# Four reorderings in a vision tower's per-image pipeline: row store, router ordering, next-pass normalisation, router chunks

## Chip, cores and metric

One core of one Trainium2 chip. The metric is the device time of one execution in microseconds. A core has TensorE (PE), VectorE (DVE), ScalarE (ACT) and GpSimd (POOL), and SyncE (SP), which here only issues DMAs.

## What is computed

Eight images (112 x 112 x 64) become 3136 tokens of 192 numbers each and pass through two layers. Everything is float32.

```
h = conv3x3_stride2(x) + b                      # 8 x 3136 x 192
h = h + chan_attention(layernorm(h))            # 8 heads; 24 x 24 weights from q^T k over all tokens
h = h + ffn(layernorm(h))                       # tokens 6..: gelu(x fc1 + b) fc2 + b; tokens 0..5: gated class experts
h = h + decayed_linear_attention(layernorm(h))  # u, gates, rope(q), rope(k), running sums of k v^T
h = h + switch_moe(layernorm(h))                # 16 experts, at most 64 tokens of an image in each
...
expert_idx = argmax(softmax(normed @ w_router)); priority = cumsum(onehot(expert_idx), axis=1)
keep = onehot * (priority <= 64)
out = x + router_prob * where(routed, expert_out, normed)
```

## The kernel before

An image is 28 chunks of 112 tokens, worked on as 7 quads of 4 chunks. Each engine runs its own instruction list in order, and they meet only at semaphores; nothing is scheduled by a planner. The order is the order in which the code is written, per engine.

Per image a `front` and a `back` run. `front` has three passes over the quads:

- mixing (`stage_c` on PE, `mixed` on DVE): the channel attention has been folded into one 192 x 192 matrix, `mix`. PE turns (transposes) the normalised quad `xh`, ACT copies it to `xT`, PE multiplies it by `mix`, DVE adds the result to `hc` and takes its mean and variance.
- feed-forward (`fc1_of`, `fc2_of` on PE, `gelus` on ACT, `fed` on DVE): fc1 writes PSUM banks 2 to 5 in six pieces, ACT's Gelu empties them, fc2 writes banks 6 and 7, DVE adds to `h`. The class tokens' experts (`class_turned`, `class_hidden`, `class_out`) stand between quads.
- sums (`stage_f` on PE, `ug_to_sbuf` on ACT, `s_of` on DVE): u and gates, with running sums.

`back` is the second attention (`stage_h`): `rope`, `scores`, `new_state`, `outputs`. The next image's convolution is woven into it, and the router's work for quad i-2 as well (`routed_pair` on DVE normalises one pair of chunks, `router_turn` turns them).

The routing of an image that `back` has finished (called `after` or `now`) is completed within `front` of the next image. `last_turned` and `last_logits` handle its last quad; `route_choice` and `route_prob` choose the expert; PE's `route_sums` makes running counts in banks 4 and 5; DVE's `route_order` (L1740 to L1745) turns them into `prio`; `route_places` finds the slot; `picks` and PE's `fill` scatter token numbers into `slots`. PE waits for `prio` (`ordered`) after two pieces of `fc1_of(1)`, since the next two pieces write banks 4 and 5.

Each quad of the finished image also leaves in two ways. SP stores the raw rows, `keep_rows` (h to `rows`), and the residual result, `store` (ob to `out`). `fed(i)` on DVE makes that result (`unrouted`, L1596), then waits until the raw rows of quad i have landed, since it overwrites `h` (L1575). SP also loads the class experts' second weights in two pieces of 1440 KB (`load_piece`).

DVE normalises quad 0 of the feed-forward in `first_normal` and quad 0 of the sums pass in `second_normal`, both before the statistics of that pass's last quad. ACT takes square roots for them in `deviations`: `sd0` for the first chunks, `sd` for the rest.

Of the kernel before, what the change touches and what calls it, by code (L numbers as in the profile page):

```python
# [30 lines left out]
NC = L // T  # L31
# [76 lines left out]
def build_tower(nc, xin, packed, out, rows, wi, wo_e, nb=B):  # L108
    where, total = pack_columns()
    ctx = ExitStack()  # L110
    with ctx:
# [244 lines left out]
        def _(sp):  # L356
# [54 lines left out]
            with sp.Fori(0, nb - 1) as b:  # L411
                with sp.Fori(0, NQ) as i:
                    load(b + 1, i)
                kept(b)
                load_piece(0)
                kept_and_stored(b, 0, 3)
                sp.wait_ge(pE.sem, pE.value(b + 1, "out0"))
                load_piece(1)
                kept_and_stored(b, 3, NQ)
# [20 lines left out]
        def _(pe):  # L440
# [153 lines left out]
            def front(b, after=None):  # L594
# [91 lines left out]

                def fc2_of(i):
                    g = b * NQ + i
                    pe.wait_ge(S["gelu_done"], FT * g + FT)
                    for p in range(2):  # L690

                        pe.wait_ge(S["h2_ready"], 2 * g + p + 1)
                        if p == 0:
                            pe.wait_ge(S["h1_ready"], 2 * NQ * b + 2 * NQ + 2)
                        for j in range(2):
                            for k in range(FT):
                                m = mm(PS[0:T, 6 + p, j * D:(j + 1) * D], hid[:, k, 2 * p + j, :], fc2[:, k, :],  # L697
                                       start=k == 0, stop=k == FT - 1)
                        m.then_inc(S["patches_done"], 1)
# [25 lines left out]
                def filled(i):  # L725
                    if after is not None:
                        fill(after, i)

                turn_next(-1)
                if after is not None:  # L730
                    pe.wait_ge(S["h1_ready"], 2 * NQ * b + 2 * NQ + 2)
                    hold(pe)
                    last_turned(after)
                fc1_of(0)
                if after is not None:
# [34 lines left out]
                filled(NQ - 1)  # L770
                fc2_of(NQ - 1)


                def stage_f(i, more):
# [9 lines left out]
                    for c in range(4):  # L784
# [5 lines left out]

                pipelined(pe, lambda: [turn(b * (TPASS * NQ) + 2 * NQ, p) for p in range(2)],
                          lambda i: stage_f(i, True), lambda i: stage_f(i, False))
# [300 lines left out]
        def _(act):  # L1093
# [84 lines left out]
            def front(b, after=None):  # L1178
# [41 lines left out]
                xt_out(b * (TPASS * NQ) + NQ)  # L1220
                if after is not None:
                    last_turned(after)
                act.wait_ge(dC.sem, dC.value(b * NQ + NQ - 1, "keep"))
                deviations(1, aR2, slice(4, NC), "sd")

                def gelus(i):
                    g = b * NQ + i
                    act.wait_ge(S["patches_done"], 2 * g + 2)
                    for f in range(FT):
                        act.wait_ge(S["fc1_done"], FT * g + f + 1)  # L1230
                        A(hid[:, f, :, :].rearrange("p c t -> p (c t)"), PS[:, 2 + f % 4, 0:4 * T], ACT.Gelu,  # L1231
                          bias=w("fc1_b")[:, f:f + 1]).then_inc(S["gelu_done"], 1)
# [8 lines left out]

                gelus(0)
                if after is not None:
# [29 lines left out]
                act.wait_ge(dR3.sem, dR3.value(b, "agg"))  # L1273
                deviations(2, aR3, slice(0, 4), "sd0")
                xt_out(b * (TPASS * NQ) + 2 * NQ)
                act.wait_ge(dD.sem, dD.value(b * NQ + NQ - 1, "keep"))
                deviations(2, aR3, slice(4, NC), "sd")

# [215 lines left out]
        def _(dve):  # L1494
# [267 lines left out]
            def front(b, after=None):  # L1762
# [25 lines left out]
                def first_normal():  # L1788

                    dve.wait_ge(S["h1_ready"], 2 * NQ * b + 2 * NQ + 2)  # L1790
                    dve.wait_ge(aR2.sem, aR2.value(b, "sd0"))
                    dR2.mark(nc.vector.reciprocal(rs[1][:, 0:4], rs[1][:, 0:4]), "rstd0")
                    settle(dR2, b, "rstd0")
                    dE.mark(cp(cres[:, :], h_class), "h")
                    dE.mark(ts(xc[:, :], h_class, mv[1][0:NCLS, 0, 0:1], rs[1][0:NCLS, 0:1], ALU.subtract, ALU.mult),
                            "xc")
                    next_quad(-1)

                for i in range(NQ):
                    mixed(i, first_normal if i == NQ - 1 else lambda: None)  # L1800
                    if after is not None and i == 1:
# [11 lines left out]
                def patches(b, after):  # L1813
# [3 lines left out]

                    def fed(i, amid=lambda: None):
                        g = b * NQ + i
                        if after is not None:  # L1820
                            unrouted(after, i)
                            dve.wait_ge(S["rows_written"], 16 * (after * NQ + i) + 32)
                        for p in range(2):
                            dve.wait_ge(S["bias_in"], 2 * NQ * b + NQ + i + 1)
                            dve.wait_ge(S["patches_done"], 2 * g + p + 3)
                            add_pair(i, p, 6 + p, x=hc).then_inc(S["h2_ready"], 1)
                            if p == 0 and after is not None and 0 < i < NQ - 1:
                                slots_sum(after)
                                picks(after, i)
                        dve.wait_ge(S["h2_ready"], 2 * g + 4)  # L1830
                        amid()
                        stats(dD, g, i, 2)
# [7 lines left out]
                    if after is not None:  # L1840
# [5 lines left out]
                        hold(dve)  # L1846
                    fed(0)
                    if after is not None:
                        route_order(after)
                    next_quad(1)  # L1850
                    if after is not None:
                        route_places(after)
                        picks(after, 0)
                    fed(1)
# [73 lines left out]
                    def second_normal():  # L1928

                        dve.wait_ge(aR3.sem, aR3.value(b, "sd0"))  # L1930
                        dR3.mark(nc.vector.reciprocal(rs[2][:, 0:4], rs[2][:, 0:4]), "rstd0")
                        settle(dR3, b, "rstd0")
                        normalise(b * (TPASS * NQ) + 2 * NQ, 0, 2)

                    fed(NQ - 1, second_normal)
                    if after is not None:
                        dve.wait_ge(S["slots_done"], 4 * (NQ * after + NQ - 1) + 8)
                        slots_sum(after)
                    dve.wait_ge(aR3.sem, aR3.value(b, "sd"))
                    dR3.mark(nc.vector.reciprocal(rs[2][:, 4:NC], rs[2][:, 4:NC]), "rstd")  # L1940
                    settle(dR3, b, "rstd")
# [23 lines left out]

                two_ahead(lambda i: normalise(b * (TPASS * NQ) + 2 * NQ + i, i, 2), s_of, first=1)


            def back(b, more):
# [129 lines left out]
                def stage_h(i, first=False, last=False, behind=False):  # L2099
# [4 lines left out]
                    for c in range(3):  # L2104
                        rope(i, c)
                        if behind and c < 2:
                            routed_pair(i - 2, c)
                    squares_summed(i, 0)
                    if not first:
                        variance(i - 1, 1)  # L2110
                    rope(i, 3)
                    norms(i, 0)
                    if not first:
                        deviation(i - 1, 1)
# [9 lines left out]
                    if more:  # L2124
                        conv_measured(i, first)
                    weigh(i, 0, last)
                    masked(i, 2)
# [406 lines left out]
```

## Time and profile before

| | |
|---|---|
| median of 3 runs | 5200.15 us (5186.81 to 5204.80) |
| the profiled execution's own time | 5217.67 us |
| its span | 5215.9 us |
| PE busy | 88% |
| DVE, ACT, POOL busy | 55%, 37%, 30% |
| mean granted TensorE clock | 0.931 of full |
| DMA | 32 GB/s over the span |

An image takes about 600 us; eight of them are followed by the experts, about 400 us that the change does not touch. Busy shares are averages. What counts is where PE sits idle and for whom.

### The profile page before, as it was taken

The page shows a single profiled execution, that of the slowest core. Times are in us where ns is not written, and L with a number is a line of the kernel's source. Part 1 is how long each engine was busy: PE and PEld are TensorE (multiplying, and loading weights), DVE is VectorE, ACT ScalarE, POOL GpSimd, SP SyncE. Part 2 cuts the span into 40 slices and gives each one's busy share as a digit, 9 for nine tenths or more (in the row PEclk, how much of TensorE's full clock was granted, in tenths as well). Part 3 has the DMA queues.
Part 4 walks back from the last instruction along what each step waited for, and adds up shares of the span by engine and source line. Part 5 has one row for each costly group of instructions (what it writes and reads, how often), then busy time and mean ns, then how long its engine had stood idle before and what let it go on. Part 6 is the DMA issues. An engine that isn't in the chain of part 4 may idle for free.

```text
span 5215.9 us, 144229 instructions
## 1 busy us (share of the span) xinstructions
PE 4603.9 (88%) x54006; PEld 3790.7 (73%) x54006; DVE 2893.3 (55%) x8045; ACT 1918.1 (37%) x4338; POOL 1554.6 (30%) x2206
## 2 busy tenths in 40 slices
PE   6989989898889989899898989899898988888698
PEld 6678867777677876788677776778677876676475
DVE  4346654566545664566546664566555665566432
ACT  2333443344423443244433443344433443344211
POOL 0123321333223321233223322233223331244344
PEclk8999979899999989899999989999899989899799
DMA  4000001000110002000010001000010001000233
GB/s 146 21 9 29 18 21 50 24 24 9 48 32 24 22 3 61 27 28 10 28 43 29 27 1 55 27 29 16 26 45 29 25 3 53 27 2 1 77 103 88
DMA packets 124744, 174.43 MB, mean 33 GB/s; under 512 B 6565, under 2 KB 116258, under 8 KB 122018
## 3 DMA queue, kind: packets, MB, share of 16 engines
q1 hardware_dynamic: 117794, 155.18, 9.7%
q0 software_dynamic: 6528, 13.51, 0.9%
q8 instruction: 278, 4.55, 0.3%
q14 instruction: 144, 1.18, 0.1%
HBM read 123.45 MB, written 45.23 MB: 32 GB/s over the span
## 4 chain that ended last, share of the span: by engine, by line
PE 58%; issue 22%; DVE 9%; POOL 7%; DMA 2%; ACT 2%; POOLq 0%; DVEq 0%; SPq 0%; ACTq 0%
PE PS L679 9%; PE PS L697 7%; PE PS L460 6%; PE PS L484 5%; PE PS L1067 3%; PE PS L951 3%; PE PS L901 3%; PE PS L933 2%; PE PS L1077 2%; PE PS L452 2%; POOL U L2337 2%; POOL qk L2298 2%; PE PS L836 2%; POOL U L2341 2%; PE PS L786 1%
## 5 line engine op out<-in xcount | busy, mean ns | idle before, releaser
L679 PE MATMUL PS<-xT,W 96*128 96x448 f32 x1344 | 551.0, 566 | 81.1 <-DVE U L1745 74.7
L679 PEld LDWEIGHTS PS<-xT,W 96*128 96x128 f32 x1344 | 265.0, 201 | 333.2 <-issue 318.9
L2058 DVE TENSOR_TENSOR U<-PS,cq 112x384 f32<-112x384 f32 x448 | 184.0, 452 | 566.6 <-PE PS L951 566.6
L484 PE MATMUL PS<-W,xs 128*112 128x192 f32 x2240 | 436.2, 348 | 44.3 <-issue 17.3
L697 PE MATMUL PS<-W,U 128*112 128x192 f32 x2688 | 449.7, 327 | 0.7 <-ACT U L1231 0.7
L1231 ACT ACTIVATE U<-PS,W 128x448 f32<-128x448 f32 x336 | 210.3, 634 | 618.4 <-PE PS L679 618.1
L697 PEld LDWEIGHTS PS<-W,U 128*112 128x112 f32 x2688 | 434.0, 177 | 3.5 <-ACT U L1231 1.8
L2047 DVE TENSOR_TENSOR U<-PS,W 112x336 f32<-112x336 f32 x896 | 392.6, 500 | 73.5 <-PE PS L901 64.1
L484 PEld LDWEIGHTS PS<-W,xs 128*112 128x112 f32 x2240 | 381.8, 188 | 65.5 <-DVE hc L2062 26.0
L460 PE MATMUL PS<-W,xT 96*112 96x216 f32 (+1 forms) x1792 | 380.1, 359 | 22.5 <-ACT xT L1375 21.4
L2259 POOL TENSOR_TENSOR U<-h,W 112x384 f32<-112x384 f32 x112 | 115.1, 1031 | 875.3 <-DVE U L1596 705.1
L1108 ACT ACTIVATE xT<-PS 96x448 f32<-96x448 f32 x448 | 230.5, 537 | 394.9 <-PE PS L452 393.1
L2298 POOL TENSOR_TENSOR qk<-U 112x384 f32<-112x384 f32 x224 | 227.0, 1013 | 465.1 <-DVE U L2024 464.6
L825 PE MATMUL PS<-W,xT 96*112 96x384 f32 x896 | 347.6, 512 | 15.2 <-ACT xT L1108 7.5
L460 PEld LDWEIGHTS PS<-W,xT 96*112 96x112 f32 x1792 | 311.4, 187 | 48.6 <-ACT xT L1375 34.4
L2253 POOL TENSOR_TENSOR hc<-hc,W 112x768 f32 x112 | 205.4, 1834 | 446.5 <-ACT xh L1189 343.4
L2337 POOL TENSOR_TENSOR U<-U 112x192 f32<-112x192 f32 x224 | 128.6, 596 | 673.6 <-DVE hc L2062 529.3
L1360 ACT ACTIVATE state<-PS 32x144 f32<-32x144 f32 x864 | 242.4, 281 | 185.8 <-PE PS L912 178.4
L452 PE MATMUL PS<-W,xh 112*96 112x112 f32 x1792 | 257.7, 275 | 49.1 <-DVE xh L1554 42.1
L901 PE MATMUL PS<-U 32*112 32x112 f32 x5376 | 251.3, 283 | 51.3 <-DVE U L2024 34.1
L951 PE MATMUL PS<-U 112*32 112x48 f32 (+1 forms) x21504 | 281.4, 209 | 2.5 <-issue 2.5
L933 PE MATMUL PS<-state,U 128*112 128x192 f32 x1344 | 270.8, 339 | 9.1 <-DVE U L2058 8.5
(296 smaller groups left out, 9078.9 us busy)
## 6 DMA issues: line engine op xcount, KB each, us to landing
xs<-xin SPq DMA_DIRECT2D x112, 560.0 KB, 4.0
U<-packed SPq DMA_DIRECT2D x16, 1440.0 KB, 7.0
rows<-h SPq DMA_DIRECT2D x56, 343.0 KB
out<-U SPq DMA_DIRECT2D x56, 336.0 KB, 2.9
W<-wi SPq DMA_DIRECT2D x16, 576.0 KB, 4.7
hc<-wo_e SPq DMA_DIRECT2D x16, 576.0 KB, 5.6
W<-packed SPq DMA_DIRECT2D x1, 5472.0 KB, 15.5
W<-packed SPq DMA_DIRECT2D x1, 3840.0 KB, 14.1
```

Of the source, the lines that this page charges most:

```text
L452: t = tr(PS[0:DH, first + p, (2 * k + j) * T:(2 * k + j + 1) * T], xh[:, 2 * p + j, k * DH:(k + 1) * DH], ident[0:T, 0:T])
L460: m = mm(PS[0:T, bk, j * n:(j + 1) * n], x[:, k, 2 * p + j, :], weight[:, k, at:at + n], start=k == 0, stop=k == 1)
L484: m = mm(o, xs[:, p, plane, (2 * j + row) * OUTW:(2 * j + row + 2) * OUTW], conv_w[:, tap, :], start=tap == 0, stop=tap == TAPS - 1, skip_ ...
L679: m = mm(PS[:, 2 + f % 4, 0:4 * T], halves["fc1"][:, k, f * 128:(f + 1) * 128], xT[:, k, :, :].rearrange("p c t -> p (c t)"), start=k == 0 ...
L697: m = mm(PS[0:T, 6 + p, j * D:(j + 1) * D], hid[:, k, 2 * p + j, :], fc2[:, k, :], start=k == 0, stop=k == FT - 1)
L825: m = mm(bank(2 + c, T, 2 * D), xT[:, k, c, :], halves["wqkv"][:, k, 0:2 * D], start=k == 0, stop=k == 1)
L901: m = mm(PS[0:T, 2 + j, k * T:(k + 1) * T], kT[lanes, k, :], qT[lanes, c % 3, k, :], start=True, stop=True)
L933: mm(PS[0:T, k // 2, (k % 2) * 12 * HD:(k % 2 + 1) * 12 * HD], qT[:, c % 3, k, :], state[:, c % 2, k, :, :].rearrange("p j d -> p (j d)"), ...
L951: m = mm(PS[at:to, n // 8, (n % 8) * 3 * HD:(n % 8 + 1) * 3 * HD], att[:, c % 2, k, j, at:to], v3[:, c, n, :, :].rearrange("p j d -> p (j ...
L1360: m = A(state[lanes, (c + 1) % 2, :, j, :], PS[lanes, 7, 0:9 * HD].rearrange("p (k d) -> p k d", k=3), ACT.Copy)
L2047: tt(att[:, c % 2, :, j, :], bank(2 + j, T, 3 * T).rearrange("p (k t) -> p k t", k=3), spread(tri, 1, 3), ALU.mult).then_inc(S["s_out"], 1)
L2298: tt(qk[:, c, :, 0:HD], rope1[:, c, :, :], rope2[:, c, :, :], ALU.add).then_inc(S["qk_ready"], 1)
```

## The change

Four groups of edits, none of which alters what is computed.

1. SP issues the row store of quad 0 ahead of `load_piece(0)`. DVE does `route_order`, `next_quad(1)` and `route_places` ahead of `fed(0)`; `picks(0)` stays behind it.
2. `first_normal` moves from `mixed(6)` to `mixed(5)`; PE's `last_turned` and its wait for the mixing results move into `fc1_of(0)`, behind its second piece; ACT's `last_turned` moves into `gelus(0)` likewise.
3. `second_normal` runs in `fed(6)` ahead of the additions; PE turns quad 0 of the sums pass between the halves of `fc2_of(6)`; quad 1 is normalised ahead of the last statistics. `sd0` covers 24 chunks instead of 4, behind the statistics of quad 5.
4. In `stage_h`, DVE's `routed_pair` calls move from behind `rope(i, 0)` and `rope(i, 1)` to behind `norms(i, 0)` and ahead of `weigh(i, 0)`.

```
@@ sync
                 kept(b)
+                keep_rows(b, 0)
                 load_piece(0)
-                kept_and_stored(b, 0, 3)
+                store(b, 0)
+                kept_and_stored(b, 1, 3)
@@ tensor, fc2_of(i, amid) and the feed-forward
                         if p == 0:
                             pe.wait_ge(S["h1_ready"], 2 * NQ * b + 2 * NQ + 2)
+                        else:
+                            amid()
...
-                if after is not None:
-                    pe.wait_ge(S["h1_ready"], 2 * NQ * b + 2 * NQ + 2)
-                    hold(pe)
-                    last_turned(after)
-                fc1_of(0)
+                fc1_of(0, results_added)
...
-                fc2_of(NQ - 1)
+                fc2_of(NQ - 1, lambda: [turn(b * (TPASS * NQ) + 2 * NQ, p) for p in range(2)])
...
-                pipelined(pe, lambda: [turn(b * (TPASS * NQ) + 2 * NQ, p) for p in range(2)],
+                pipelined(pe, lambda: hold(pe),
@@ scalar
-                if after is not None:
-                    last_turned(after)
...
                     for f in range(FT):
+                        if f == 2:
+                            amid()
...
-                deviations(2, aR3, slice(0, 4), "sd0")
+                act.wait_ge(dD.sem, dD.value(b * NQ + NQ - 2, "keep"))
+                deviations(2, aR3, slice(0, NC - 4), "sd0")
@@ vector
-                    mixed(i, first_normal if i == NQ - 1 else lambda: None)
+                    mixed(i, first_normal if i == NQ - 2 else lambda: None)
...
                             dve.wait_ge(S["rows_written"], 16 * (after * NQ + i) + 32)
+                        amid()
...
                         dve.wait_ge(S["h2_ready"], 2 * g + 4)
-                        amid()
+                        behind()
                         stats(dD, g, i, 2)
...
-                    fed(0)
-                    if after is not None:
                         route_order(after)
                     next_quad(1)
                     if after is not None:
                         route_places(after)
+                    fed(0)
+                    if after is not None:
                         picks(after, 0)
...
-                    fed(NQ - 1, second_normal)
-                    if after is not None:
-                        dve.wait_ge(S["slots_done"], 4 * (NQ * after + NQ - 1) + 8)
-                        slots_sum(after)
+                    fed(NQ - 1, second_normal, lambda: normalise(b * (TPASS * NQ) + 2 * NQ + 1, 1, 2))
...
-                two_ahead(lambda i: normalise(b * (TPASS * NQ) + 2 * NQ + i, i, 2), s_of, first=1)
+                two_ahead(lambda i: normalise(b * (TPASS * NQ) + 2 * NQ + i, i, 2), s_of, first=2)
...
                     for c in range(3):
                         rope(i, c)
-                        if behind and c < 2:
-                            routed_pair(i - 2, c)
...
                     norms(i, 0)
+                    if behind:
+                        routed_pair(i - 2, 0)
...
+                    if behind:
+                        routed_pair(i - 2, 1)
                     weigh(i, 0, last)
```

VectorE, behind the router's probabilities (`keepp`, the copy to h), before. The rows are instructions in program order without times; a scalar_tensor_tensor with W and PS is the scan of `route_order`.

```order
L1735 COPY h<-prob 112x28
...
L1596 SCALAR_TENSOR_TENSOR U<-U,prs,xg 112x192 x2
...
L1575 TENSOR_TENSOR h<-hc,PS 112x2x192
L1562 BN_STATS bns<-h 112x6 x4
...
L1571 COPY mv<-bnv 112x8
L1740 SCALAR_TENSOR_TENSOR U<-W,PS 112x448
...
L1743 TENSOR_TENSOR U<-U,PS 112x448
...
L1745 TENSOR_TENSOR U<-U,PS 112x448
```

The same place in the changed kernel, whose lines are numbered seven higher here:

```order
L1742 COPY h<-prob 112x28
L1507 REGISTER_ALU
L1747 SCALAR_TENSOR_TENSOR U<-W,PS 112x448
L1507 REGISTER_ALU
L1750 TENSOR_TENSOR U<-U,PS 112x448
L1507 REGISTER_ALU
L1752 TENSOR_TENSOR U<-U,PS 112x448
...
L1603 SCALAR_TENSOR_TENSOR U<-U,prs,xg 112x192 x2
...
L1582 TENSOR_TENSOR h<-hc,PS 112x2x192
```

The three instructions of the ordering now stand directly behind the copy; the residual results, the wait for the landed rows, the additions and the statistics follow it.

TensorE, from the last quad of the feed-forward (fc2, L697) to the first product of the sums pass (L460), before:

```order
L697 MATMUL PS<-W,U 112x192 x24
L448 ISA
L452 MATMUL PS<-W,xh 96x112 x4
L448 REGISTER_ALU
L452 MATMUL PS<-W,xh 96x112 x4
L339 UNCONDITIONAL_BRANCH
```

and in the changed kernel:

```order
L701 MATMUL PS<-W,U 112x192 x12
L450 ISA
L454 MATMUL PS<-W,xh 96x112 x4
L450 REGISTER_ALU
L454 MATMUL PS<-W,xh 96x112 x4
L701 MATMUL PS<-W,U 112x192 x12
L339 UNCONDITIONAL_BRANCH
```

The eight turns moved from behind fc2 to its middle.

## Rows read from the trace of the kernel before

**Rows 1.** The page's first part: busy time, share of the span, instructions.

```profile
PE 4603.9 (88%) x54006; PEld 3790.7 (73%) x54006; DVE 2893.3 (55%) x8045; ACT 1918.1 (37%) x4338; POOL 1554.6 (30%) x2206
```

**Rows 2.** Waits, whole span: engine, line, waited for: us in total, times, longest.

```profile
PE PS L679 <- DVE U L1745: 74.7, 7, 10.8
...
PE PS L452 <- DVE xh L1554: 42.1, 22, 2.2
...
PE PS L901 <- DVE U L2024: 34.1, 49, 1.1
```

**Rows 3.** Timeline of PE around fc1 of quad 1: start us, us, [idle before <-releaser].

```profile
753.86 3.17 PE L679 MATMUL PS<-xT,W 96*128 96x448 f32 x8
767.52 9.56 PE L679 MATMUL PS<-xT,W 96*128 96x448 f32 x16 [10.49 <-DVE U L1745]
...
778.30 3.63 PE L638 MATMUL PS<-W,xcT 96*32 96x512 f32 x32 [0.27 <-ACT xcT L1250]
...
791.47 6.20 PE L679 MATMUL PS<-xT,W 96*128 96x448 f32 x16
...
4350.86 8.19 PE L679 MATMUL PS<-xT,W 96*128 96x448 f32 x16 [10.49 <-DVE U L1745]
```

**Rows 4.** Timeline of DVE, from the residual results to the picks of quad 0.

```profile
753.87 2.15 DVE L1596 SCALAR_TENSOR_TENSOR U<-U,prs,xg 112x192 f32<-112x192 f32 x4 [0.53 <-DVE h L1735]
761.92 1.02 DVE L1575 TENSOR_TENSOR h<-hc,PS 112x384 f32<-112x384 f32 x2 [5.90 <-DMA rows<-h]
...
764.99 1.08 DVE L1740 TENSOR_TENSOR_SCAN U<-W,PS 112x448 f32<-112x448 f32 x1
...
766.76 0.62 DVE L1745 TENSOR_TENSOR U<-U,PS 112x448 f32<-112x448 f32 x1
...
771.83 1.12 DVE L1583 TENSOR_SCALAR U<-W,posx 112x128 f32<-112x128 f32 x4 [0.28 <-DVE posx L1759]
```

**Rows 5.** Timeline of SP's queue: issues of the piece and of quad 0's rows.

```profile
753.58 0.34 SPq L374 DMA_DIRECT2D U<-packed  x1
754.55 0.38 SPq L382 DMA_DIRECT2D rows<-h  x1
```

**Rows 6.** Timelines of ACT, DVE and PE, from mixing to feed-forward, images 1 and 2.

```profile
721.07 0.28 ACT L1215 ACTIVATE rs<-mv,W 112x4 f32<-112x4 f32 x1
...
724.33 1.02 DVE L1575 TENSOR_TENSOR hc<-hc,PS 112x384 f32<-112x384 f32 x2
...
726.86 1.70 PE L452 MATMUL PS<-W,xh 112*96 112x112 f32 x8 [2.23 <-DVE xh L1554]
...
729.85 12.57 PE L679 MATMUL PS<-xT,W 96*128 96x448 f32 x24
...
1329.62 9.67 PE L679 MATMUL PS<-xT,W 96*128 96x448 f32 x24
```

**Rows 7.** Timelines of ACT and PE, from feed-forward to sums, image 1.

```profile
883.73 0.30 ACT L1215 ACTIVATE rs<-mv,W 112x4 f32<-112x4 f32 x1
...
890.65 1.14 PE L452 MATMUL PS<-W,xh 112*96 112x112 f32 x8 [1.88 <-DVE xh L1554]
...
901.55 0.49 PE L788 MATMUL PS<-U,W 112*112 112x192 f32 x2
```

**Rows 8.** Stretches: us, busy (x) of PE, PEld, DVE, ACT, POOL, granted clock, DMA.

```profile
767.50:774.90 7.40, 7.38 (x11) 3.58 (x12) 4.91 (x13) 1.27 (x2) 0.00 (x0) 0.55 0.00 0
...
1486.00:1497.60 11.60, 7.88 (x50) 6.98 (x50) 7.75 (x26) 3.32 (x7) 2.68 (x5) 1.00 0.10 34
```

**Rows 9.** Timelines of DVE and PE in one quad of the second attention.

```profile
1151.49 1.34 DVE L1688 TENSOR_SCALAR xh<-h,mv,rs 112x192 f32 x2
...
1156.19 0.86 PE L901 MATMUL PS<-U 32*112 32x112 f32 x24 [1.05 <-DVE U L2024]
...
1158.01 0.30 DVE L2081 RECIPROCAL ost<-ost 112x24 f32<-112x24 f32 x1 [1.28 <-ACT ost L1370]
```

**Rows 10.** Timeline of PE in the second attention, the looped quads' first pass.

```profile
1085.71 0.71 PE L912 MATMUL PS<-U,qk 112*32 112x48 f32 x24 [3.13 <-issue]
```

More of the change, by code:

```diff
@@ L685, in turn_next, with fc2_of @@
                         turn(b * (TPASS * NQ) + NQ + i + 1, p)
-                def fc2_of(i):
+                def fc2_of(i, amid=lambda: None):
                     g = b * NQ + i
@@ L727, in filled, with results_added @@
                         fill(after, i)
-                turn_next(-1)
-                if after is not None:
-                    pe.wait_ge(S["h1_ready"], 2 * NQ * b + 2 * NQ + 2)
-                    hold(pe)
-                    last_turned(after)
-                fc1_of(0)
+                def results_added():
+                    if after is not None:
+                        pe.wait_ge(S["h1_ready"], 2 * NQ * b + 2 * NQ + 2)
+                        hold(pe)
+                        last_turned(after)
+                turn_next(-1)
+                fc1_of(0, results_added)
                 if after is not None:
@@ L1220, in front, with gelus @@
                 xt_out(b * (TPASS * NQ) + NQ)
-                if after is not None:
-                    last_turned(after)
                 act.wait_ge(dC.sem, dC.value(b * NQ + NQ - 1, "keep"))
                 deviations(1, aR2, slice(4, NC), "sd")
-                def gelus(i):
+                def gelus(i, amid=lambda: None):
                     g = b * NQ + i
@@ L1240, in left @@
                         residual(after, i)
-                gelus(0)
+                gelus(0, (lambda: last_turned(after)) if after is not None else (lambda: None))
                 if after is not None:
@@ L1273, in front @@
                 act.wait_ge(dR3.sem, dR3.value(b, "agg"))
-                deviations(2, aR3, slice(0, 4), "sd0")
+                act.wait_ge(dD.sem, dD.value(b * NQ + NQ - 2, "keep"))
+                deviations(2, aR3, slice(0, NC - 4), "sd0")
                 xt_out(b * (TPASS * NQ) + 2 * NQ)
                 act.wait_ge(dD.sem, dD.value(b * NQ + NQ - 1, "keep"))
-                deviations(2, aR3, slice(4, NC), "sd")
+                deviations(2, aR3, slice(NC - 4, NC), "sd")
                 def ug_to_sbuf(i, more):
@@ L1788, in first_normal @@
                 def first_normal():
-                    dve.wait_ge(S["h1_ready"], 2 * NQ * b + 2 * NQ + 2)
                     dve.wait_ge(aR2.sem, aR2.value(b, "sd0"))
@@ L1816, in next_quad, with fed @@
                         normalise(b * (TPASS * NQ) + NQ + i + 1, i + 1, 1, x=hc)
-                    def fed(i, amid=lambda: None):
+                    def fed(i, amid=lambda: None, behind=lambda: None):
                         g = b * NQ + i
@@ L1826, in fed @@
                             add_pair(i, p, 6 + p, x=hc).then_inc(S["h2_ready"], 1)
-                            if p == 0 and after is not None and 0 < i < NQ - 1:
+                            if p == 0 and after is not None and i > 0:
                                 slots_sum(after)
-                                picks(after, i)
+                                if i < NQ - 1:
+                                    picks(after, i)
                         dve.wait_ge(S["h2_ready"], 2 * g + 4)
-                        amid()
+                        behind()
                         stats(dD, g, i, 2)
@@ L1852, in patches @@
                         route_places(after)
+                    fed(0)
+                    if after is not None:
                         picks(after, 0)
@@ L1930, in second_normal @@
                         dve.wait_ge(aR3.sem, aR3.value(b, "sd0"))
-                        dR3.mark(nc.vector.reciprocal(rs[2][:, 0:4], rs[2][:, 0:4]), "rstd0")
+                        dR3.mark(nc.vector.reciprocal(rs[2][:, 0:NC - 4], rs[2][:, 0:NC - 4]), "rstd0")
                         settle(dR3, b, "rstd0")
                         normalise(b * (TPASS * NQ) + 2 * NQ, 0, 2)
-                    fed(NQ - 1, second_normal)
-                    if after is not None:
-                        dve.wait_ge(S["slots_done"], 4 * (NQ * after + NQ - 1) + 8)
-                        slots_sum(after)
+                    fed(NQ - 1, second_normal, lambda: normalise(b * (TPASS * NQ) + 2 * NQ + 1, 1, 2))
                     dve.wait_ge(aR3.sem, aR3.value(b, "sd"))
-                    dR3.mark(nc.vector.reciprocal(rs[2][:, 4:NC], rs[2][:, 4:NC]), "rstd")
+                    dR3.mark(nc.vector.reciprocal(rs[2][:, NC - 4:NC], rs[2][:, NC - 4:NC]), "rstd")
                     settle(dR3, b, "rstd")
```

## The prediction

> **What bounds the kernel now.** I read the page's busy shares first: PE 88%, DVE 55%, nothing else near [rows 1]. PE sets the end, so a gain is PE idle time or PE time at the lower clock. Then the waits of PE, longest in total [rows 2]. Three concern this change. PE's fc1 waits 74.7 us for the router's ordering (L1745), 7 times, once for each image whose predecessor is being routed. PE's turns wait 42.1 us for normalised rows (L1554), 22 times: one in each of the eight images at the entry of the feed-forward, the others at the entry of the sums pass. PE's scores wait 34.1 us for rope (L2024), 49 times, about one per quad of the second attention. Last I read the timelines at those places for what is behind each wait.
>
> **Part 1, the ordering.** In image 1, PE finishes the first two pieces of fc1(1) at 757.03 and stands until 767.52 [rows 3]. DVE shows why: the residual results end at 756.0, DVE stands 5.90 us for the landing of quad 0's raw rows, adds at 761.92, takes statistics and only then scans, 764.99, and finishes `prio` at 767.38 [rows 4]. The rows land late because SP issued them at 754.55, behind the piece issued at 753.58 [rows 5]. After the change the three instructions of the ordering start where the residual results started, about 754.1 (route_sums end when fc1(1) begins, 753.86, plus the handoff). They last 2.4 us, from 764.99 to 767.38 in rows 4, so `prio` is there at 756.5, before PE asks at 757.0. All seven waits go: 74.7 us.
>
> The wait also costs behind itself. The 16 matmuls after it take 9.56 us in image 1 and 8.19 in image 7, the same 16 of quad 2 take 6.20 [rows 3]; the granted clock of their stretch is 0.55, mostly the lower level, 1.2 GHz [rows 8]. Over the seven images (five rows of 9.5 to 9.7, two of 8.1 to 8.2) these durations sum to 64.4 against 43.4 at the full clock: 21.0 us more. Without the pause I expect the full clock throughout. The Trainium skill ("TensorE: Matmul & The Clock Gate", part 1) says the array falls to half rate after idleness and returns only after sustained work; here the trace agrees, with 0.55 after 10.49 us of idling. Part 1 is worth 74.7 + 21.0 = 96 us.
>
> What is late next? `fed(0)`. It starts behind next_quad(1) and the places, which in rows 4 lie between 767.38 and the picks at 771.83, so 4.5 us: 761.0. The residual results take 2.15, the additions 1.02, the statistics about 2, so picks(0) run from 766.2 to 767.4. PE needs them for its fill behind class_hidden, which in rows 3 ends 14.4 us after fc1(1) resumes (778.30 + 3.63 - 767.52), less 3.4 for the clock: 757.0 + 11.0 = 768.0. The cover is 0.6 us; each microsecond beyond costs 7 us in all. The rows' landing doesn't bind: even at its present 7.4 us from issue (754.55 to 761.92) it would be there at 761.0, before 763.2. On SP, the piece is issued about 1 us later and is first needed some 50 us on; the result store of quad 0 waits for `fed(0)`, 7 us later than now, and behind it quad 1's rows, which DVE needs only after fc2(1), at about 773. I cost that at nothing. If this queue lost more than 5 us, DVE and then PE would feel it.
>
> **Part 2, entry of the feed-forward.** The last mixing products end at 724.63; PE idles 2.23 us for quad 0's rows, turns at half clock, does last_turned, and finishes fc1(0) at 742.42: 17.8 us [rows 6]. In image 2 the same stretch ends at 1339.29, 14.7 us; the other five are 14.6 to 14.9. After the change `sd0` is at hand at 721.4 and DVE's sixth additions end at about 722.2, so the quad is normalised by 724.3, before PE asks. PE then turns (0.93), waits about 0.9 for ACT's copy, which last_turned covered before, and does fc1 at full speed (six pieces of 1.53, 9.1) with last_turned inside (0.93): 11.9 us. The last additions come 2 us later, 727.4, but PE asks for them at about 729.5. ACT's Gelu of piece 0 moves little, since it follows the last statistics, now at 729.4; pieces 4 and 5 wait only for the Gelus of 0 and 1, at 732.3. Sum: seven images 106.4 - 7 x 11.9 = 23; image 0 has no last_turned, 15.7 against 10.9, of which I count 4. Together 27 us. Bounds: 18 (the idling alone) and 35.
>
> **Part 3, entry of the sums pass.** Now fc2(6) ends at 888.77 (890.65 less 1.88), the turns come late twice, and stage_f(0) ends at 902.04 in image 1, 13.3 us later [rows 7]; in image 2 the same stretch is 11.6 us at clock 1.00 [rows 8]. The eight values: 10.1 in image 0, then 13.3, 11.6, 13.2, 13.3, 11.6, 11.6, 13.2. After: ACT's `sd0` for 24 chunks ends where that for 4 does, 884.03, so xh of quad 0 is ready at 885.0 and 885.65. PE reaches the middle of fc2(6) at 884.7, loses 0.6 waiting and 0.95 turning, and ends fc2 at 890.2. Then tiles and turns run without a wait (4.1). The next bound is DVE: additions, quad 1's normalisation, statistics, ACT's `sd`, ACT's copy of u, 4.9 us after fc2; PE waits 0.8 for that, then 2.6 of products. That is 1.4 + 7.6 = 9.0 us from the old end of fc2, so 87.7 - 63 = 25, and 1 in image 0: 26 us. Whether the lower clock appears here differs between images with the same 1.87 and 1.69 us of idling (four of seven), so 12 us of it are chance. Bounds: 10 and 33.
>
> **Part 4, router chunks.** In a looped quad the two `routed_pair` calls take 1.7 and 1.34 us between ropes, and PE waits 1.05 for the fourth rope; the quads at the loop's edges wait 0.2 to 0.4 [rows 9]. Without them the fourth rope waits for its own product and comes 0.77 earlier. But the first pair now stands between norms(0) and `deviation`, where DVE idles 1.28 us [rows 9]; the pair needs 1.34 to 1.7, so of the 0.77 about 0.45 remain once PE meets `turn_outputs`. The second pair goes ahead of weigh(0), where DVE waits for PE too, and may push it by 0.1. Three looped quads at 0.45 and 0.3 for the others, times 8: 12 us. Bounds: -5 (weigh(0) pushed 0.1 in every quad and nothing gained) and 34 (all waits for rope gone [rows 2]).
>
> **The sum.** 96 + 27 + 26 + 12 = 161 us. Against the profiled execution's own 5217.67 that is 5056.7; that execution is 17.5 above the median of the runs, so 5200.15 - 161 = 5039.
>
> **The rivals.**
> 1. *A new wait takes part of the ordering's.* The fill finds picks(0) late, or fc2(1) its additions. For: the cover is only 0.6 us, and DVE, now less idle, has everything in one file. Against: each step is timed above. At 3 us per image, with some lower clock after it, 21 to 35 us come back: 5065 to 5075.
> 2. *The clock doesn't return.* New short waits (0.9, 0.6, 0.8) at the entries leave PE at the lower level as long as now. Parts 2 and 3 then lose some 25 us: 5064. The skill's page says that the count of slow matmuls varies from run to run of one kernel, which would shift single images either way; no run here shows it.
> 3. *The ordering edit does nothing:* PE's wait is held by something else that ends as late, such as the counts of `route_sums`. Then only 65 us come: 5135. Against: the counts are in at 753.9.
> 4. *Slower.* The pauses may hide the arrival of instruction code: PE has waits of 3.13 us with no releaser but issue [rows 10], one an image. Taking out the long pause would uncover them. It must cost more than 161 us, 23 per image, seven such waits; PE's list grows by three rows. 5200 to 5230.
>
> **How the numbers follow.** Forecast 0.73, rival 1 0.12, rival 2 0.08, rival 3 0.03, rival 4 0.02, more gain than forecast 0.02. The bounds of parts 2 to 4 together, not all at once, give 15 either way about 5039 and the runs differ by 18 among themselves; with rivals 1 and 2 the range is 5010 to 5082. A measurement of this kernel tells 0.3%, 16 us, from nothing. Faster 0.96, same 0.02, slower 0.02.
>
> **What would show it.** Right: no wait of L679's successor for the ordering, and the 16 matmuls at 6.2; no wait of PE for xh at the entry of the feed-forward; the wait in fc2(6) under 1 us, and one near 0.8 before the first running sums; scores waiting under 0.4 for rope. Wrong: a wait of fill for the picks, of the additions for landed rows, or L912 and L933 waiting longer in the second attention.

## The result and the profile after

| | before | after |
|---|---|---|
| median | 5202.48 us (4 runs, 5186.81 to 5217.78) | 5038.03 us (4 runs, 5033.31 to 5045.42) |
| ratio, 95% interval | | 0.9685 [0.9654, 0.9717] |
| the profiled execution's own time | 5217.67 us | 5033.31 us |
| its span, mean granted clock | 5215.9 us, 0.931 | 5031.5 us, 0.950 |

The change takes 164 us off the medians, 147 to 180 by the interval; 5039 was forecast. The profiled executions differ by 184.4: that of before lies 15 us above its median, that of after 5 below.

The page's first part, after (before: [rows 1]):

```profile
PE 4535.7 (90%) x54006; PEld 3742.5 (74%) x54006; DVE 2866.6 (57%) x8045; ACT 1917.2 (38%) x4338; POOL 1547.7 (31%) x2206
```

The instruction counts are the same on every engine. PE is busy 68 us less with the same matmuls, while the mean granted clock rises from 0.931 to 0.950; the other 116 us of the 184 were idle. The waits of PE, whole span (us in total, times, longest), against [rows 2]:

```profile
PE PS L502 <- DVE coef L2015: 84.9, 8, 10.7
PE PS L462 <- DVE hc L1582: 25.2, 27, 1.4
PE PS L918 <- issue: 24.7, 7, 3.7
PE PS L476 <- DVE U L1590: 24.5, 13, 6.4
...
PE PS L907 <- DVE U L2029: 13.7, 42, 0.6
...
PE PS L792 <- ACT U L1293: 8.0, 8, 1.0
...
PE PS L681 <- ACT xT L1114: 5.4, 8, 0.7
...
PE PS L454 <- DVE xh L1561: 3.4, 7, 0.5
```

The ordering is gone from the list. Turns wait 3.4 us for normalised rows, from 42.1; scores wait 13.7 for rope, from 34.1. New are 8.0 for ACT's copy of u and 5.4 for its copy of the turned quad at the entry of the feed-forward, both once an image. PE's timeline in image 1 around fc1(1), where [rows 3] had the 10.49:

```profile
729.38 0.91 PE L594 MATMUL PS<-U,W 112*112 112x448 f32 x2
730.13 9.19 PE L681 MATMUL PS<-xT,W 96*128 96x448 f32 x24
...
740.54 3.63 PE L640 MATMUL PS<-W,xcT 96*32 96x512 f32 x32 [0.27 <-ACT xcT L1256]
744.11 1.07 PE L476 MATMUL PS<-U 112*128 112x16 f32 x8
```

All six pieces run as one group of 24, 9.19 us, at the full clock, and the fill (L476) follows without a wait. DVE's timeline there (before: [rows 4]):

```profile
730.34 1.09 DVE L1747 TENSOR_TENSOR_SCAN U<-W,PS 112x448 f32<-112x448 f32 x1 [0.72 <-PE PS L594]
...
732.11 0.62 DVE L1752 TENSOR_TENSOR U<-U,PS 112x448 f32<-112x448 f32 x1
...
737.25 2.15 DVE L1603 SCALAR_TENSOR_TENSOR U<-U,prs,xg 112x192 f32<-112x192 f32 x4 [0.33 <-DVE posx L1766]
739.33 1.00 DVE L1582 TENSOR_TENSOR h<-hc,PS 112x384 f32<-112x384 f32 x2
...
742.56 1.11 DVE L1590 TENSOR_SCALAR U<-W,posx 112x128 f32<-112x128 f32 x4
```

The ordering ends at 732.73, 2.6 us after fc1(1) began; PE asks at about 733.2. The additions of quad 0 no longer wait for the landed rows: the residual results end at 739.40, and the rows were issued at 730.17, ahead of the piece (before: [rows 5]):

```profile
730.17 0.39 SPq L382 DMA_DIRECT2D rows<-h  x1
730.61 0.48 SPq L374 DMA_DIRECT2D U<-packed  x1
```

The picks run from 742.56 to 743.67; the fill comes at 744.11.

DVE's waits for landed rows fall from 73.0 us in 14 waits to 33.0 in 7, and don't vanish. The seven that are left, 3.9 to 5.8 us, one for each image that is being routed, stand in `fed(3)`: SP issues quad 3's rows behind the second piece, as before (in image 1 the piece at 784.95, the rows at 785.94). They cost PE nothing that its timeline shows: around this one, from 785.74 to 802.63, its rows follow each other without a wait. A landing wait counts by what stands behind it in the list.

The entry of the feed-forward on PE, image 1 (before: [rows 6]):

```profile
704.32 2.86 PE L462 MATMUL PS<-U,xT 96*112 96x192 f32 x16 [1.18 <-DVE hc L1582]
707.02 0.93 PE L454 MATMUL PS<-W,xh 112*96 112x112 f32 x8
708.63 3.27 PE L681 MATMUL PS<-xT,W 96*128 96x448 f32 x8 [0.68 <-ACT xT L1114]
711.74 0.93 PE L571 MATMUL PS<-W,xg 112*96 112x112 f32 x8
712.51 6.19 PE L681 MATMUL PS<-xT,W 96*128 96x448 f32 x16
```

PE goes from mixing into the turns with no gap, waits 0.68 for ACT's copy instead of the 0.9 forecast, and ends fc1(0) at 718.70, 11.5 us after the last mixing products.

One thing that the printed change leaves out: the last quad's `slots_sum` is not dropped from `fed(6)`. It moves between the two additions, where DVE takes 0.16 us for it (image 1, 848.43) and then waits for PE anyway.

Adding up such stretches of PE's timeline over the eight images places the gain (us in the profiled execution):

| stretch of PE | before | after | change |
|---|---|---|---|
| end of mixing to end of fc1(0) | 122.1 | 91.9 | -30.2 |
| from there to end of fc1(6) | 1080.6 | 982.0 | -98.6 |
| fc2(6) and first quad of sums | 167.3 | 144.7 | -22.6 |
| second attention, quads 2 to 5 | 1401.3 | 1382.8 | -18.5 |
| its quad 6 to the next mixing | 450.1 | 430.3 | -19.8 |
| all else in the eight images | 1424.5 | 1428.5 | +4.0 |

The last two rows hold stretches that no edit touches as well. These move by 10 us and more either way between executions (the entry of the second attention, untouched, takes 235.9, 246.2 and 236.1 in before, after and e10), with what PE runs at the lower clock.

The column "before" is one execution too. Over all the profiled kernels that lack the part in question, the first row's stretch takes 116.9 to 122.1 us, the third's 162.8 to 174.8 and the fourth's 1395.7 to 1402.7; with the part, 91.9 every time, 144.7 every time (turns in the middle of fc2), and 1380.9 to 1385.5. So part 2 is worth 25 to 30 us in its stretch, part 3 18 to 30 and part 4 10 to 22, and the table shows one draw of each. The 12 us between the third row's bounds are the 12 that the prediction called chance.

### The profile page after: what moved, and what is told of

It is laid out like the page before. It is cut to its first block, busy times and chain, and to the rows that moved or that the text cites. A ratio compares the mean times of both kernels' runs of the same rounds, so it can differ in the third digit from the quotient of the medians.

```text
span 5031.5 us, 144203 instructions
## 1 busy us (share of the span) xinstructions
PE 4535.7 (90%) x54006; PEld 3742.5 (74%) x54006; DVE 2866.6 (57%) x8045; ACT 1917.2 (38%) x4338; POOL 1547.7 (31%) x2206
## 4 chain that ended last, share of the span: by engine, by line
PE 60%; issue 22%; POOL 7%; DVE 7%; ACT 3%; DMA 1%; POOLq 0%; DVEq 0%; ACTq 0%; SPq 0%
PE PS L681 9%; PE PS L701 8%; PE PS L462 6%; PE PS L486 5%; PE PS L1073 3%; PE PS L957 3%; PE PS L907 3%; PE PS L939 3%; PE PS L1083 2%; PE PS L454 2%; POOL U L2344 2%; POOL qk L2305 2%; PE PS L842 2%; POOL U L2348 2%; PE PS L792 1%
## 5 line engine op out<-in xcount | busy, mean ns | idle before, releaser
L681 PE MATMUL PS<-xT,W 96*128 96x448 f32 x1344 | 520.5, 541 | 11.2 <-ACT U L1237 5.8
L681 PEld LDWEIGHTS PS<-xT,W 96*128 96x128 f32 x1344 | 251.1, 190 | 242.6 <-issue 219.6
L462 PE MATMUL PS<-W,xT 96*112 96x216 f32 (+1 forms) x1792 | 368.0, 351 | 21.4 <-ACT xT L1382 21.4
L462 PEld LDWEIGHTS PS<-W,xT 96*112 96x112 f32 x1792 | 302.6, 182 | 46.2 <-ACT xT L1382 34.1
L957 PEld LDWEIGHTS PS<-U 112*32 112x32 f32 (+1 forms) x21504 | 247.6, 107 | 40.0 <-issue 19.7
```

The source lines that it names most:

```text
L462: m = mm(PS[0:T, bk, j * n:(j + 1) * n], x[:, k, 2 * p + j, :], weight[:, k, at:at + n], start=k == 0, stop=k == 1)
L681: m = mm(PS[:, 2 + f % 4, 0:4 * T], halves["fc1"][:, k, f * 128:(f + 1) * 128], xT[:, k, :, :].rearrange("p c t -> p (c t)"), start=k == 0 ...
L957: m = mm(PS[at:to, n // 8, (n % 8) * 3 * HD:(n % 8 + 1) * 3 * HD], att[:, c % 2, k, j, at:to], v3[:, c, n, :, :].rearrange("p j d -> p (j ...
```

## The experiments

Kernels of one group ran on the same chip against the same runs of the kernel before. The groups: the first four; the three other single parts and e8; e9 and e10; e11.

**e1: part 1 alone** (the first hunk on SP, and the reordering ahead of `fed(0)`).

```
                 kept(b)
+                keep_rows(b, 0)
                 load_piece(0)
...
-                    fed(0)
-                    if after is not None:
                         route_order(after)
...
                         route_places(after)
+                    fed(0)
```

> The kernel before with part 1 alone (row store ahead of the piece, ordering ahead of fed(0)). Forecast's theory: the seven waits of 74.7 us go and 21 us of half-clock time behind them, so 96 us less, about 5104 against 5200. Rival (a new wait refills part of it): 60 to 75 us less and a wait of the fill for the picks in the trace. Rival (the saving comes mostly from the other parts or from a clock that is better everywhere): under 60 us.

Measured 5110.08 us against 5222.19, ratio 0.9805 [0.9775, 0.9835], 102 us (86 to 117), where 96 were forecast. The stretch from fc1(0) to the end of fc1(6) is 983.6 us, from 1080.6: 97 us, three fifths of the gain.

**e2: the ordering ahead, SP's queue as before** (e1 without the hunk on SP).

> Ordering ahead of fed(0), SP's order as before (piece first, then quad 0's rows). Theory: the landing doesn't bind once the ordering is ahead: rows land 7.4 us after 754.55, DVE asks for them at 763.2; same time as with the whole of part 1, within 10 us. Rival (the store's place is half of the gain): at least 15 us slower than part 1 whole, with a wait of DVE for rows in fed(0).

Measured 5112.56, ratio 0.9805 [0.9774, 0.9836], and 983.6 us in the stretch. The same as e1. Once the ordering is ahead, DVE asks for quad 0's rows so late that they have landed, though their store is still issued behind the piece, and the store's earlier issue adds nothing that shows.

**e3: the store ahead, the ordering where it was** (the hunk on SP alone).

> SP's order changed (rows first, then the piece), DVE's order as before. Theory: the rows land about 3 us after issue instead of 7.4, so DVE adds from 757 instead of 761.9 and the ordering still stands behind statistics: prio at about 762.5, PE waits 5.5 us instead of 10.5, so 7 x 5 = 35 us less plus a little of the clock, 30 to 55 in all. Rival (the piece behind shares the transfer engines and the rows land as late as before): under 15 us less.

Measured 5180.48, ratio 0.9931 [0.9906, 0.9956], 36 us (23 to 49). DVE and PE in image 1:

```profile
750.36 1.02 DVE L1577 TENSOR_TENSOR h<-hc,PS 112x384 f32<-112x384 f32 x2 [2.08 <-DMA rows<-h]
```

```profile
755.96 8.11 PE L681 MATMUL PS<-xT,W 96*128 96x448 f32 x16 [6.66 <-DVE U L1747]
```

DVE's wait for the landing falls from 5.90 [rows 4] to 2.08 us and PE's wait by the same 3.83, from 10.49 [rows 3] to 6.66; the 16 matmuls behind take 8.11 instead of 9.56. The stretch gives 35.3 us (1080.6 to 1045.3). So the chain of the forecast is right link by link: landing, additions, statistics, scan, fc1. Part 1's two edits are not additive, 36 and 102 us alone and 102 together: the second takes the ordering off the chain that the first shortens.

**e7: PE kept busy in the pause.** The kernel before, with 13 products into PSUM bank 0, which nobody reads, ahead of the wait for the ordering.

```
                def ordered():
                    if after is not None:
+                        for n in range(13):
+                            mm(PS[:, 0, 0:4 * T], halves["fc1"][:, 0, 0:128],
+                               xT[:, 0, :, :].rearrange("p c t -> p (c t)"), start=True, stop=True)
```

> The kernel before, with 13 products of 96x128 by 96x448 into the unused PSUM bank 0 issued by PE ahead of its wait for the ordering, about 10 us of work that fills the pause of 10.5 us; their results are not read. Theory (a fifth of part 1's gain is the clock): the 16 matmuls behind take 6.2 us instead of 8.1 to 9.7, so 7 x 3 = 21 us less although the pause itself stays. Rival (the matmuls are slow for another reason, such as Gelu's pace): time within 5 us of before or longer.

PE's timeline in image 1:

```profile
738.82 3.17 PE L679 MATMUL PS<-xT,W 96*128 96x448 f32 x8
741.83 9.94 PE L704 MATMUL PS<-xT,W 96*128 96x448 f32 x26
752.30 6.25 PE L679 MATMUL PS<-xT,W 96*128 96x448 f32 x16 [0.53 <-DVE U L1748]
```

The 16 matmuls come 10.31 us after the end of the two pieces, where it was 10.49, and take 6.25 us instead of 9.56. The granted clock over them (752.30 to 758.50) is 1.00, where [rows 8] had 0.55. The total falls to 5185.69, ratio 0.9940 [0.9919, 0.9960]: 31 us (21 to 42), where the sum had 21.0 for the clock. The priced term is at the edge of the interval. The stretch that holds it falls by 21.6 (1080.6 to 1059.0), the size forecast; the rest is in fc1(0) (122.1 to 117.2) and elsewhere, ahead of the added products or far from them. The same stretch reads 116.9 to 119.1 in the five other kernels that leave it as it was, so this part is not theirs.

**e4, e5, e6: parts 2, 3 and 4, each alone.**

> The kernel before with part 2 alone (first_normal a quad earlier, last_turned inside the first fc1). Theory: seven entries of the feed-forward get 3 to 6 us shorter, image 0 by 4.5, about 30 us less in all (27 forecast). Rival (the clock does not return, or the entry only passes its gain to a later wait): under 15 us less.

> Part 3 alone (sums pass prepared inside the last quad of the feed-forward). Theory: about 24 us less (26 forecast), 3 an image. Rival (turns in the middle of fc2 and a later last statistics give it back): under 10 us less.

> Part 4 alone (router chunks moved in the second attention). Forecast's theory: 12 us less, since the first pair needs 1.3 to 1.7 us in a gap of 1.28 and gives 0.3 back. Theory after the trace of the changed kernel: 26 us less, 0.75 in each of four quads and 0.25 in a fifth per image, because the pairs cost 0.97 and 0.67 us where DVE was waiting anyway. Boundary at 19.

| | median | ratio | its stretch, before and with it |
|---|---|---|---|
| part 2 | 5188.08 (12 runs) | 0.9970 [0.9947, 0.9993] | 122.1 to 91.9 |
| part 3 | 5184.77 (12 runs) | 0.9965 [0.9948, 0.9983] | 167.3 to 144.7 |
| part 4 | 5186.09 (12 runs) | 0.9962 [0.9942, 0.9981] | quads 2 to 5: 1401.3 to 1383.8 |

Against 5206.74 (29 runs). Each alone moves its own stretch by what it moves in the whole change; the totals, 16 us (4 to 28), 18 (9 to 27) and 20 (10 to 30) by the ratios, are too coarse to decide between the lines drawn beforehand, and the stretches do. Part 2's total is only 16, although its stretch gives 30.2: with it alone, the stretch of fc2(6) and the sums' first quad takes 174.8 us instead of 167.3. That is the place where in the kernel before the lower clock comes in some images and not in others [rows 8] (e3, which edits nothing near it, has 172.5); part 3 takes most of the idling there away. For part 4, e6's "four quads of 0.75" was a quad too many: PE's wait for rope before the first scores falls from about 1.03 to 0.28 us in quads 3, 4 and 5, from 0.4 to 0.28 in quad 2, and from 0.25 to nothing in quad 6. Over eight images that is 20.4 us, the whole fall from 34.1 to 13.7. By the four ratios multiplied the whole would be 0.9704; it is 0.9685, within its interval.

**e9: the cover of the fill.** The changed kernel, with a reciprocal of 112 x 336 between `fed(0)` and the picks.

```
                     fed(0)
                     if after is not None:
+                        nc.vector.reciprocal(coef[:, 0, :, :], spread(w("pos"), 1, HL))
                         picks(after, 0)
```

> The changed kernel with one reciprocal of 112x336 (2.25 us by an equal row of the trace of before) on DVE between fed(0) and picks(0); its result goes to a tile not in use there. Theory (the cover of the fill is 0.4 us in the changed kernel's trace): PE's fill waits about 1.8 us per image, 7 x 1.8 = 13 us more than the changed kernel, about 5051. Rival (there is more slack than that, DVE and PE meet later anyway): no wait of PE for the picks of quad 0 and within 5 us of the changed kernel.

Measured 5036.86, ratio 0.9665 [0.9639, 0.9690] against 5214.51. DVE and PE in image 1:

```profile
748.53 2.25 DVE L1861 RECIPROCAL coef<-W 112x336 f32<-112x336 f32 x1
```

```profile
751.09 1.07 PE L476 MATMUL PS<-U 112*128 112x16 f32 x8 [0.76 <-DVE U L1590]
```

The delay of 2.25 us gives a wait of 0.76, so the cover is about 1.5 us. I had counted 0.6 from the last of the four picks, but each product of the fill needs only its own pick, and PE can begin behind the first. The fill's wait rises from 24.5 to 29.7 us in the span, 5.2 for seven images, where 13 were expected, or none by the rival. The total doesn't show it.

**e8: another wait of PE.** The longest wait that is left, 84.9 us, stands at the entry of the second attention: PE clears the sums' bank (L502) and turns only once DVE has made all of `coef`. The clearing needs only the banks that DVE reads last for "sum", some 7 us earlier (by the two rows below). ACT's part of `stage_h(0)`, which does read `coef`, gets the wait instead.

```
                 pe.wait_ge(aG.sem, aG.value(b, "state0"))
-                pe.wait_ge(dG.sem, dG.value(b, "ga"))
+                pe.wait_ge(dG.sem, dG.value(b, "sum"))
...
                     pair_out(b * (TPASS * NQ) + 3 * NQ, p, 6)
+                act.wait_ge(dG.sem, dG.value(b, "ga"))
+                hold(act)
                 stage_h(0, first=True)
```

> The changed kernel, and PE waits at the entry of the second attention for the running sums' last reading of PSUM (sum) instead of the last coefficient (ga); ACT takes over the wait for ga ahead of its first copy of v. Theory: of the 10.6 us that PE waits there per image, the turns and the first three heads (about 7 us) move into the wait, so 8 x 6 = 50 us less than the changed kernel, about 4990. Rival (DVE's coefficients and ropes bound the entry whatever PE does, and the first quad waits elsewhere): under 20 us less.

Measured 4984.81, ratio 0.9567 [0.9539, 0.9596]; by the two ratios about 61 us less than the changed kernel, with some 20 either way, where 50 were expected. The wait in image 1, in the changed kernel and in e8:

```profile
925.55 1.81 PE L502 MATMUL PS<-W 112*128 112x144 f32 x6 [10.60 <-DVE coef L2015]
```

```profile
917.06 1.81 PE L502 MATMUL PS<-W 112*128 112x144 f32 x6 [3.47 <-DVE U L1999]
```

Its total falls by 57.1, from 84.9 to 27.8 us, and the entry from 246.2 to 191.3. From the end of the products ahead of the wait to the first scores it is 159.4 us over eight images instead of 217.4: nothing else takes the wait's place.

**e10: the turns behind fc2(6) again.** The changed kernel with the early normalisations, but PE turns quad 0 of the sums pass behind fc2(6), as before.

```
-                fc2_of(NQ - 1, lambda: [turn(b * (TPASS * NQ) + 2 * NQ, p) for p in range(2)])
+                fc2_of(NQ - 1)
...
-                pipelined(pe, lambda: hold(pe),
+                pipelined(pe, lambda: [turn(b * (TPASS * NQ) + 2 * NQ, p) for p in range(2)],
```

> The changed kernel, but PE turns quad 0 of the sums pass behind the last fc2 as before, DVE's and ACT's early work kept. Theory: most of part 3 is the early normalisation; the place of the turns gives back only the 0.5 us wait in fc2 and exposes ACT's copy, 0.9 us, so under 1 us an image, within 8 us of the changed kernel, about 5042. Rival (the turns' place is what matters): at least 15 us more than the changed kernel.

Measured 5008.01, ratio 0.9624 [0.9600, 0.9648], against 0.9665 for e9 and 0.9685 for the changed kernel. I expected no difference within 8 us, and the rival at least 15 us more. Both fell: it is faster. PE in the changed kernel, image 1:

```profile
842.98 4.15 PE L701 MATMUL PS<-W,U 128*112 128x192 f32 x24
847.61 1.14 PE L454 MATMUL PS<-W,xh 112*96 112x112 f32 x8 [0.48 <-DVE xh L1561]
848.59 4.07 PE L701 MATMUL PS<-W,U 128*112 128x192 f32 x24
...
857.60 0.58 PE L792 MATMUL PS<-U,W 112*112 112x192 f32 x2 [0.98 <-ACT U L1293]
```

and DVE and ACT beside it:

```profile
852.69 0.56 DVE L1582 TENSOR_TENSOR h<-hc,PS 112x384 f32<-112x384 f32 x1 [4.11 <-PE PS L701]
...
856.36 0.17 DVE L1578 COPY mv<-bnv 112x8 f32<-112x8 f32 x1
```

```profile
856.56 0.30 ACT L1221 ACTIVATE rs<-mv,W 112x4 f32<-112x4 f32 x1 [7.23 <-DVE mv L1578]
857.02 0.95 ACT L1293 ACTIVATE U<-PS 112x432 f32<-112x432 f32 x2 [0.16 <-issue]
```

PE in e10:

```profile
851.12 8.05 PE L699 MATMUL PS<-W,U 128*112 128x192 f32 x48
859.01 0.93 PE L454 MATMUL PS<-W,xh 112*96 112x112 f32 x8
860.29 1.71 PE L462 MATMUL PS<-W,xT 96*112 96x216 f32 x8 [0.34 <-ACT xT L1112]
...
864.14 0.58 PE L790 MATMUL PS<-U,W 112*112 112x192 f32 x2
```

What bounds this stretch is the chain behind the end of fc2: last additions, a normalisation, statistics, ACT's square root, ACT's copy of u, and only then the running sums (L792). Turns in the middle of fc2 put off its end, which comes 9.68 us after its start instead of 8.05: 1.63 later, 0.48 of them waiting and most of the rest turning. The chain behind it is as long as before, 4.94 us in the changed kernel and 4.97 in e10. Behind fc2 the same turns run while that chain does. From the start of fc2 to the first running sum it is 14.62 us in the changed kernel and 13.02 in e10. Over eight images the stretch is 132.6 us instead of 144.7, 12 us less. The ratios of e10 and e9, which ran together, are 21 us apart, 5 of them e9's own reciprocals; with intervals of 13 us on each side, 12 and 16 are not told apart.

**e11: e8 and e10 together.**

> Both gains beyond the changed kernel together: the earlier wait at the entry of the second attention (51 us by its own run) and the turns of the sums pass behind fc2 as before (12 us by the stretches of its trace, 1.5 an image). They lie in different stages, so they should add: about 4973, and the stretch from fc1(6) to the end of the sums' first quad 132.6 us over eight images instead of 144.7. Rival (the turns' gain was the clock of one run and not the order): the stretch reads 144 again and the time stays at 4985.

Measured 4963.34 (5 runs, 4953.64 to 4974.81), ratio 0.9547 [0.9525, 0.9569] against 5196.14. Both stretches keep what each gave alone (132.6 us for fc2(6) and the first sums; the entry takes 170.4, and the stretch from quad 6 to the next mixing 442.2 where e10 had 419.9, so that these two are best read together). Its rival is out: the order's gain came again. This is the fastest version by the medians, 1.4% below the changed kernel by the ratios; from e8 the total alone doesn't tell it (0.9567, and the intervals overlap).

## Why the forecast held, point by point

**Part 1, 96 us: right.** e1's stretch gives 97, the full change's 98.6. The wait is all gone (74.7); e3 shows each link of the chain behind it; e7 shows the 21 us of the clock apart from the wait. All 24 matmuls of fc1(1) take 9.19 us, where the 16 behind the pause alone took 9.56 [rows 3]. In e7, products that nobody reads kept the clock as well.

**Part 2, 27 us: right, and 30.2 measured.** 11.5 us per image against 11.9 forecast, 0.2 of it because ACT's copy came after 0.68. Of the 30.2, 3 to 5 us are that one execution of before (its 122.1 against 116.9 to 119.1 elsewhere).

**Part 3, 26 us: close, and 22.6 measured.** By the executions of the other kernels it could have read 18 to 30, so that 26 and 22.6 are not told apart. The two waits are 0.48 and 0.98 where 0.6 and 0.8 were forecast. What the working missed is not in the size but in the choice: it named the chain of DVE and ACT behind fc2 as the next bound, and still didn't see that it starts at fc2's end, which the moved turns put off. So part 3 gives less than it could.

**Part 4, 12 us: mis-sized.** Quads 2 to 5 give 17.5 us in e6 and 18.5 in the whole change, quad 6 comes on top; PE's waits for rope give 20.4. (The term's own numbers, three quads at 0.45 and 0.3 more, make 13.2.) It failed at the price of the moved pairs. I took their 1.34 to 1.7 us along to the new place, which left 0.45 of the 0.77. In the changed kernel they are shorter. DVE in one quad of the second attention (before: [rows 9]):

```profile
1111.52 0.97 DVE L1695 TENSOR_SCALAR xh<-h,mv,rs 112x192 f32 x2
1112.88 0.30 DVE L2086 RECIPROCAL ost<-ost 112x24 f32<-112x24 f32 x1 [0.39 <-ACT ost L1377]
...
1122.12 0.67 DVE L1695 TENSOR_SCALAR xh<-h,mv,rs 112x192 f32 x2 [0.21 <-issue]
```

The group of this line, all images, in the profile after (busy us, mean ns of one | idle before):

```profile
L1695 DVE TENSOR_SCALAR xh<-h,mv,rs 112x192 f32 (+1 forms) x192 | 92.0, 520 | 5.8 <-issue 5.8
```

and in the profile before:

```profile
L1688 DVE TENSOR_SCALAR xh<-h,mv,rs 112x192 f32 (+1 forms) x192 | 128.4, 708 | 0.0
```

The same 192 instructions take 36 us less. A pair of 0.97 fits into the 1.28 us that DVE idled there with 0.39 to spare, so all of the 0.77 stays: a looped quad takes PE 42.32 us instead of 43.07.

What goes with the shorter durations stands in GpSimd's timeline. In the kernel before, the second call of [rows 9] ends at 1152.83 (1151.49 + 1.34), and beside it runs

```profile
1151.65 1.07 POOL L2298 TENSOR_TENSOR qk<-U 112x384 f32<-112x384 f32 x1 [1.19 <-DVE U L2024]
```

which ends at 1152.72. This is GpSimd's part of the rope that DVE has just handed over, so a call directly behind a rope meets it. Taken one by one, 138 of the 192 instructions took more than 0.40 us in the kernel before and 73 in the changed one, and every one of these 211 ended 0.11 to 0.12 us after an instruction of GpSimd did. The 110 in the changed kernel that no instruction of GpSimd overlaps took 0.37 to 0.38 us; before there was none of that kind. e6, with part 4 alone, has the same 73 and 110. That the looped quads pick their rows by a register is not the reason: the last quad stands behind the loop and has fixed addresses, and there, too, an instruction behind a rope took 1.055 us before (image 1, 1237.02). The traces show this tie without an exception; no run changes GpSimd's work alone.

**The sum.** Measured by stretches, 98.6 + 30.2 + 22.6 + 18.5 = 170 us and some of quad 6, against 161; by the medians, 164. The forecast of 5039 is a microsecond from the result by luck in part: the runs of one kernel differ by 12 to 31 us, the interval of the gain is 147 to 180, and against the stretches parts 1, 2 and 4 were 2.6, 3.2 and 6.5 us low and part 3 was 3.4 high.

**The rivals.** 1, the fill late: no, and e9 shows that the cover was larger than I had it. 2, the clock stays low: no; the turns at the entry of the feed-forward take 0.93 instead of 1.70 [rows 6]. 3, the ordering edit does nothing: no, by e2 it is all of part 1. 4, instruction code uncovered: no. PE's waits on "issue" ahead of the second attention's first looped quad are 24.7 us in seven waits (L918) where the kernel before had 22.2 in seven (L912); the kernels with one part of the change or none (e1 to e7) have 22.5 to 26.0. What these waits are, no run tells.

## What to carry to other kernels

A wait of one engine is worth reading back through its releaser's own queue: here the three instructions that PE needed stood behind a wait for a DMA that had nothing to do with them, and moving them ahead gave nearly three times what the DMA's earlier start did. The same wait in `fed(3)` stayed, and cost PE nothing. Add the time at the lower clock behind a pause to the pause. Before work is moved forward into a busy block, ask what starts at the block's end: it is put off by all that is inserted, while the same work behind the block may be free. And before a duration is carried along to a new place, look at what the neighbouring engine does at both: the moved pairs cost 1.34 to 1.7 us beside GpSimd's work and 0.67 to 0.97 where there was less or none.

## What was not expected of the hardware

- A VectorE instruction (112 x 192, float32) took 0.37 to 0.38 us with GpSimd idle beside it, and up to 1.22 us while GpSimd was at work; whenever it took more than 0.40 it ended 0.11 to 0.12 us after an instruction of GpSimd (211 of 384 instructions in before and after together).
- Thirteen products that nobody reads, in a pause of 10.5 us, gave back 3.3 us in the 16 matmuls behind it (9.56 to 6.25), 21.6 us over seven such pauses; the total fell by 31 us (21 to 42).
- The store of quad 0's raw rows, issued at 754.55 behind the piece [rows 5], let DVE go on 7.4 us later [rows 4]; in e3, issued at 746.17 ahead of the piece, 4.2 us later (750.36).
